# When seven expert reloads start in a fused decoder layer, with two smaller reorderings

## The edit

- The reloads of experts 1, 2 and 4 move from slots 1, 2 and 3 of the last step to slots 5, 8 and 11. The reload of expert 5 moves from slot 4 to behind the first gathered tile, those of experts 6 and 7 one step further into the first product tiles. The expert biases (`be_rows`) go ahead of the reload of expert 3 instead of behind it.
- In the last step GpSimd makes its four row marks and the chain for 1/sqrt (`pool_rstd`) before it normalises the last head's probabilities, not after. VectorE makes its row marks and the token table one slot later.
- In steps 0 and 1, the projections of the next step start at slot 4, not 2.
- The load of the cross-attention value weights is issued by ScalarE at slot 0 of step 7, not by SyncE.

```diff
@@ fill_slots
-    first = out_slots[1] if with_output else out_slots[0]
+    first = out_slots[1] if with_output else out_slots[0] + 2
@@ act_load_experts
-            if n == 1:
+            if n == 5:
                 act.wait_ge(qk_full, 4 * STEPS)
                 act.wait_ge(v_full, 2 * STEPS)
-                act.wait_ge(x_turned, 2 * STEPS)
-                act.wait_ge(c_turned, 2 * B)
                 for k in range(2):
                     act.wait_ge(split_out[k], 16 * 14)
-            if n in (1, 2, 3, 4):
-                load_expert(act, (1, 2, 4, 5)[n - 1])
+            if n in (5, 8, 11):
+                load_expert(act, {5: 1, 8: 2, 11: 4}[n])
             if n == H + 1:
-                act.wait_ge(folded, EARLY)
-                load_expert(act, 3)
-            if n == H + 2:
                 act.wait_ge(scored, head(STEPS - 1, H - 1))
                 act.wait_ge(turned, head(STEPS - 1, 13))
                 act.dma_start(be_rows[:, :, :], a["expert_bias"].rearrange("(a e) d -> a e d", a=1).broadcast_to((P, NE, D))).then_inc(be_in, 16)
+            if n == H + 2:
+                act.wait_ge(folded, EARLY)
+                load_expert(act, 3)
@@ act_step
+                if isinstance(i, int) and i == B - 1 and n == 0:
+                    act.wait_ge(qk_full, 4 * B)
+                    load_matrix(act, "cross_v")
@@ dve_step
                     if n == H - 1:
-                        dve_row_hot(dve, 0)
                         for k in range(2):
                             dve_gate(dve, EARLY - 1, k)
                     if n == H:
+                        dve_row_hot(dve, 0)
+                    if n == H + 1:
                         dve_tokens(dve, 0)
@@ pool_step
             for n in range(H):
+                if not nxt and n == H - 1:
+                    pool_row_hot(pool)
+                    pool_rstd(pool, i - 1)
                 pool_norm(pool, i, kind, n)
                 if before2 and n == end[("o", 3)] + 4:
                     pool_rstd(pool, i - 2)
-                if not nxt and n == H - 1:
-                    pool_row_hot(pool)
-                    pool_rstd(pool, i - 1)
@@ load_weights
-            if i == B - 1:
-                sp.wait_ge(qk_full, 4 * B)
-                load_matrix(sp, "cross_v")
@@ act_experts
-            act.wait_ge(index_ready, 1)
-            act.wait_ge(ends_ready, 2)
-            load_expert(act, 6)
             hi(0)
-            act.wait_ge(o_full, 2 * STEPS)
-            load_expert(act, 7)
+            act.wait_ge(x_turned, 2 * STEPS)
+            act.wait_ge(c_turned, 2 * B)
+            load_expert(act, 5)
...
                 if j == 0:
                     act_norm_rows(act, STEPS - 1)
+                    act.wait_ge(index_ready, 1)
+                    act.wait_ge(ends_ready, 2)
+                    load_expert(act, 6)
                 if j == 1:
                     act_logits(act, 6)
+                    act.wait_ge(o_full, 2 * STEPS)
+                    load_expert(act, 7)
```

## What the kernel has to compute

```python
x = _layernorm(x + self_attention(x, Wq, bq, Wk, bk, Wv, bv, Wo, bo, prior_lambda))
x = _layernorm(x + cross_attention(x, ctx_1024, Wq, Wk, Wv, Wout, b_out))   # causal: keys 0..223 matter

gate_logits = xf @ Wg.T + bg
topk_vals, topk_idx = jax.lax.top_k(gate_logits, 2)
gate_w = jax.nn.softmax(topk_vals, axis=-1)
all_out = jnp.einsum('nd,ehd->neh', xf, We) + be
sel = jnp.take_along_axis(all_out, topk_idx[:, :, None], axis=1)
x = _layernorm(x + jnp.sum(sel * gate_w[:, :, None], axis=1))
```

## The kernel as it stood

| | |
|---|---|
| time, median of 3 | 899.71 us (898.5 to 903.34) |
| span of the profiled execution | 902.6 us |
| TensorE matmul busy | 773.5 us (86%) |
| VectorE busy | 591.6 us (66%) |
| ScalarE busy | 474.1 us (53%) |
| GpSimd busy | 442.1 us (49%) |

### One profiled run, no edit

The page is one execution under the profiler, slowest core; times in us unless marked ns, Lnnn a source line. Parts: engine busy times, 40 slices in busy tenths (PEclk is TensorE's granted clock), DMA queues, the critical chain, the costliest instruction groups (busy, mean ns, idle before and its releaser), DMA issues. The chain is left out here.

```text
span 902.6 us, 19485 instructions
## 1 busy us (share of the span) xinstructions
PE 773.5 (86%) x5840; PEld 645.0 (71%) x5840; DVE 591.6 (66%) x2258; ACT 474.1 (53%) x1511; POOL 442.1 (49%) x633
## 2 busy tenths in 40 slices
PE   5788899999999999998999999998276999988720
PEld 4667788888888888887788788786254787866510
DVE  4365787777867677777877877786173556456545
ACT  4465777777676676666665665666241211112202
POOL 0144556546465363656656455463135456645512
PEclk9899999999999999999999999999577999999975
DMA  7675577876877566576565857657818744577763
GB/s 212 159 200 126 153 209 212 230 194 170 239 197 178 131 177 160 143 178 179 151 165 153 214 129 190 174 137 257 273 50 333 269 158 152 167 228 233 205 184 114
DMA packets 83385, 166.60 MB, mean 185 GB/s; under 512 B 14624, under 2 KB 39552, under 8 KB 82144
## 3 DMA queue, kind: packets, MB, share of 16 engines
q1 hardware_dynamic: 71232, 118.83, 49.6%
q10 hardware_dynamic: 5184, 24.12, 7.9%
q0 software_dynamic: 6880, 22.55, 7.7%
HBM read 75.51 MB, written 36.96 MB: 125 GB/s over the span
## 5 line engine op out<-in xcount | busy, mean ns | idle before, releaser
L885 ACT ACTIVATE probs<-probs,neg_max 112x224 f32<-112x224 f32 (+1 forms) x512 | 229.1, 451 | 90.2 <-DVE neg_max L1063 82.1
L1349 POOL TENSOR_TENSOR probs<-probs,recip 112x448 f32<-112x448 f32 x128 | 118.8, 933 | 159.8 <-DVE recip L1085 159.8
L1346 POOL TENSOR_TENSOR probs<-probs,recip 112x112 f32<-112x112 f32 (+1 forms) x256 | 114.6, 471 | 161.6 <-DVE recip L1085 161.4
L1063 DVE CUSTOM_DVE_ANT_0 probs<-score_bank,late_bias 112x224 f32<-112x224 f32 (+1 forms) x384 | 126.5, 366 | 98.7 <-PE turn_bank L681 96.4
L466 PE MATMUL proj_bank<-src_x,weights 128*128 128x224 f32 x1152 | 153.3, 284 | 7.5 <-DVE weights L864 3.8
L466 PEld LDWEIGHTS proj_bank<-src_x,weights 128*128 128x128 f32 x1152 | 140.6, 197 | 11.1 <-issue 6.2
L681 PE MATMUL turn_bank<-ident,probs 112*112 112x112 f32 x896 | 131.8, 264 | 11.4 <-ACT probs_t L897 5.8
L669 PE MATMUL score_bank<-stack 96*112 96x224 f32 (+1 forms) x512 | 99.7, 277 | 27.3 <-DMA stack<-qk 19.3
L669 PEld LDWEIGHTS score_bank<-stack 96*112 96x112 f32 x512 | 82.0, 180 | 41.1 <-DMA stack<-qk 19.6
L466 PE MATMUL proj_bank<-weights,attended 128*112 128x512 f32 x384 | 105.8, 418 | 4.3 <-DVE src_x L792 2.0
L899 DVE COPY probs_t<-turn_bank 112x448 f32<-112x448 f32 (+1 forms) x192 | 107.3, 559 | 0.0
(11 more groups left out here) (172 smaller groups left out, 1256.6 us busy)
## 6 DMA issues: line engine op xcount, KB each, us to landing
stack<-qk SPq DMA_DIRECT2D x384, 112.0 KB, 2.9
experts<-split_experts ACTq DMA_DIRECT2D x7, 2048.0 KB, 11.3
split_experts<-early_stage SPq DMA_DIRECT2D x20, 512.0 KB, 4.0
values<-values_next SPq DMA_DIRECT2D x32, 224.0 KB, 4.5
x_rows<-rows SPq DMA_DIRECT2D x16, 448.0 KB, 4.3
comb_y<-y_rows SPq DMA_DIRECT2D x16, 448.0 KB, 7.1
raw_early_stage<-in_experts ACTq DMA_DIRECT2D x20, 256.0 KB, 5.0
split_experts<-late_stage SPq DMA_DIRECT2D x8, 512.0 KB, 5.0
```

The source lines that it names most:

```text
L885: last = nc.scalar.activation(probs[:, r, qt, 0:w], probs[:, r, qt, 0:w], ACT.Exp, bias=neg_max[:, r, qt:qt + 1], scale=-1.0, accum_out=ro ...
L1063: last = nc.vector.tensor_tensor_reduce(probs[:, r, qt, 0:w], score_bank[n % 2][0:T, qt * S:qt * S + w], bias[:, qt, 0:w], -SCALE, -MASKED ...
L1346: last = nc.gpsimd.tensor_tensor(probs[:, r, qt, 0:w], probs[:, r, qt, 0:w], recip[:, r, qt:qt + 1].broadcast_to((T, w)), ALU.mult)
L1349: last = nc.gpsimd.tensor_tensor(probs[:, r], probs[:, r], recip[:, r, :].rearrange("p (a b) -> p a b", b=1).broadcast_to((T, NT, S)), ALU ...
```

## On the chip

The edit saved 2.5% of the run time.

| | before | after |
|---|---|---|
| time, median of 4 runs | 901.49 us | 878.89 us (876.48 to 880.19) |
| ratio | 1 | 0.9749 (95%: 0.971 to 0.9788) |
| span of the profiled execution | 902.6 us | 877.1 us |

What follows compares the result with a forecast made beforehand. The prediction took TensorE to bound most of the span, but not where the change acts. It summed 18 + 3 + 2 + 1 = 24 us off 899.7 us to 875.7 us; it gave no range, only a contrary case of 903 us.

Steps and rivals of the forecast that it cites:

- 18 us for a wait of TensorE: Before head 8 of the last step: nearly all of TensorE's 19.31 us wait goes, 18 us, with 1 us left.
- 3 us for its clock: At 650 to 660 us: idle time left TensorE at granted clock 0.50; with no such gap, 3 us back.
- 2 us for gathers: Before the first gathered tile: a 4.35 us wait shrinks with bias rows earlier and one reload later, 2 us.
- 1 us for the order of work on GpSimd: Last step: GpSimd's 2.83 us of row marks and root chain fill time spent waiting for VectorE, 1 us.
- zero for the projections of steps 0 and 1: Steps 0 and 1: later projections thin slots 2 and 3 but relieve a slack stretch of TensorE, zero.
- The other side: Before the gathers: piled-up reloads and bias rows return 19 us, empty early slots add 3 us: 903 us; no chance given.

## Review

### Why the prediction was right in its total, and wrong in two of its terms

The change gained 22.6 us by the medians (901.49 to 878.89 us, ratio 0.9749, interval 0.971 to 0.9788) and 25.5 us between the two profiled spans. The prediction took 24 us off 899.7 us (the median of three runs), which gives 875.7 us: 18 us for a wait of TensorE, 3 us for its clock, 2 us for gathers, 1 us for the order of work on GpSimd, and nothing for the rest.

**The main cause: the wait of TensorE before head 8 of the last step, 19.31 us, is gone.** Before, four reloads of 2,048 KB were issued in the first slots of that step, from 618 us on, while the twelve stack copies of 112 KB were being issued from 615.5 us on, and the last nine of these took 15.4 us (median) to land. Now the first reload is issued at 624.79 us, behind the last stack copy, a copy lands in 2.3 us, and head 8 starts at 625.09 us without waiting. The prediction took 18 us for this; it was 19.3. With the new places of the reloads and the bias rows alone, the stretch from the middle of step 14 to the last expert product became 18.8 us shorter, and the kernel took 886.83 us. With two of the reloads put back in slots 1 and 2, the wait was 8.04 us and the kernel took 886.65 us. So the wait grows with what is issued ahead: 0, 8.04 and 19.31 us for none, two and four reloads. The Trainium skill, "DMA: Bandwidth & Descriptors", section "Issuing engines are not separate DMA queues", says that DMAs of different engines end up on the same 16 DMA engines and interleave. The traces agree: the reloads come from ScalarE's queue and the stack copies from SyncE's, and the second still went from 2.3 to 15.4 us.

**The late start matters, the spacing little.** With four reloads back to back from slot 5 on, head 8 did not wait either. The cost was 4.49 us of VectorE waiting for a store of rows caught in the burst, and 2.2 us up to the last product; the kernel took 881.82 us.

**Wrong: 3 us for a higher clock.** The prediction held that the half clock from 650 to 660 us came from the 19 us of idle time, and that 3 us would come back without it. Part of the clock did come back: over the 34 us from head 8 on, the granted clock went from 0.67 to 0.80, and TensorE was busy 25.1 us in place of 28.3. It still fell to half, after idle times of 1.14 and 1.28 us between 625 and 629 us, and the two matmuls of head 10 took 0.72 us, as before the change. The time did not follow. From head 11 to head 12 the changed kernel was 2.1 us faster (5.00 us, not 7.13, the half clock being over). From head 8 to head 11 it was 2.2 us slower (8.06 us, not 5.87), as TensorE had to wait for VectorE and ScalarE there, which had caught up during the long wait before the change. The lead of the changed kernel was 23.4 us at head 8 and 23.2 us at the product that makes the row numbers, 33 us later. What failed is the step from a higher clock to a shorter stretch: over these 33 us it brought nothing.

**Right in size: the gathers and the order on GpSimd.** The prediction took 2 us and 1 us. From the product of the row numbers to the first expert product the lead grew from 23.2 to 28.0 us:

- 1.3 us up to the first gather. GpSimd's marks and root chain do fill time in which it waited, so its residual add behind them starts earlier beside VectorE's chain of row numbers, and the VectorE operation that it holds up took 0.85 us, not 2.17. With only the old order put back, such an operation took 2.27 us, and the stretch from the residual add in step 14 to the first expert tile was 0.8 us longer (83.30 us, not 82.48); the kernel took 880.42 us, which alone shows nothing. The 1 us was about right, for a wait of VectorE that the prediction does not name.
- 3.5 us from there to the first product, where TensorE waits 1.99 us for the first gather and not 4.35.

Over the expert tiles it lost 2.4 us again (161.18 to 163.62 us from the first bias add to the last), because the reloads of experts 5, 6 and 7 now run beside the gathers of the first tiles, with the DMA engines at 412 GB/s from 680 to 690 us:

```profile
680.00:690.00 10.00, 8.59 (x49) 6.71 (x48) 4.92 (x16) 2.07 (x4) 5.22 (x6) 1.00 1.02 412
```

With experts 6 and 7 five and seven tiles later, the slow step from the fourth to the fifth tile fell from 6.60 to 4.64 us (4.27 before the change), but later gathers waited instead and the kernel took 879.16 us. The net from the row numbers to the last tile is 2.1 us, where 3 us were forecast. The loss in the profile of the changed kernel is a mild one: in four other runs with the same three reloads beside the first tiles, the slow step took 8.87 to 9.23 us, and in each the granted clock fell to about half in it, where it stayed at 1.00 in the changed kernel.

The order on GpSimd has a price too: its marks now run beside VectorE's own marks and took 5.44 us in place of 2.83; with the old order put back they took 2.80 us. The Trainium skill, "SBUF — State Buffer", section "Who interferes with whom", says that a VectorE instruction with two SBUF inputs contends with a GpSimd instruction that reads SBUF. The trace agrees: VectorE's comparison at 650.69 us has two inputs in SBUF, and GpSimd's marks begun at 650.30 us are twice as long.

**Wrong: zero for the projections of steps 0 and 1.** The prediction saw slots 2 and 3 thinned and a slack stretch relieved, and called it even. It was 3.2 us in the pair of profiles, at GpSimd's residual add in step 2. With the projections put back at slot 2 this add came 4.1 us later and the kernel took 882.28 us; over eight profiles it started at 139.4 to 141.4 us with slot 2 and at 133.3 to 136.1 us with slot 4. Projections at slot 2 finish while the copies of the previous ones are still being moved: ScalarE waited 6.5 us (before) and 6.3 us (put back) to write `qk` until the stack copies had read it. At slot 4 that wait does not appear between 56 and 100 us. The wait stood in the profile before, under ScalarE, and the prediction read only TensorE's busy time there.

**Left out: the load of the cross-attention value weights.** The stretch with it took 78.25 and 78.42 us in the two profiles with the load on SyncE and 77.40 to 77.44 us in the six with it on ScalarE: 0.8 to 1.0 us. It was not undone alone.

**The total was right partly by luck.** The 3 us credited to the clock did not come, and 4.0 us came from two parts that were put at nothing or left out.

**The other side.** The strongest way to no gain was that the reloads, now later, pile up before the gathers and give the 19 us back there, and that the empty slots of steps 0 and 1 cost 3 us. The reloads gave back 2.4 us, and the slots gained 3.2 us.

### What to carry to other kernels

A bulk load without a near deadline should be issued behind the small copies that have one: compare the us to landing of the small ones with and without the large one beside them (2.3 and 15.4 us here). In this kernel two loads of 2,048 KB ahead cost a wait of 8 us and four cost 19 us. When the wait is gone, look for what the moved bytes now run beside, as they are not fewer. A long wait also lets the other engines catch up, so a higher clock behind it is worth something only where TensorE sets the pace. And to judge where work is placed in a stretch, read the waits of all engines there, not only the busy time of the one at the limit: 6.5 us of ScalarE waiting for a buffer were worth 3.2 and 4.1 us in two pairs of profiles.

### What the runs showed of the hardware beside that

- The granted clock can fall in one execution and not in another at nearly the same place. Call r1, r7 and r13 GpSimd's residual adds in steps 2, 8 and 14. The three profiles in which steps 0 to 2 went fastest (r1 at 133.3 to 134.0 us) show a clock of 0.79 to 0.87 from 440 to 450 us, where the changed kernel, 2 to 3 us later in its work, has 1.00. Here the run with experts 6 and 7 later, then the changed kernel, in the same windows:

```profile
440.00:445.00 5.00, 3.51 (x32) 2.78 (x31) 4.20 (x19) 3.24 (x13) 4.71 (x8) 0.84 0.69 182
445.00:450.00 5.00, 5.00 (x40) 5.00 (x39) 2.15 (x12) 2.11 (x10) 3.55 (x10) 0.81 0.16 48
```

```profile
440.00:445.00 5.00, 3.51 (x35) 2.48 (x33) 4.89 (x15) 3.76 (x12) 4.92 (x7) 1.00 0.83 200
445.00:450.00 5.00, 5.00 (x49) 4.94 (x45) 3.62 (x17) 3.07 (x12) 4.49 (x9) 1.00 0.31 94
```

  TensorE is busy 3.51 of 5 us in the first window of both. Their stretch from r7 to r13 took 233.0 to 233.5 us, not 230.75, so that r13 came at 593.36 to 593.45 us in all three and at 593.44 us in the changed kernel. What they had gained in steps 0 to 2 was gone there. Whether the earlier arrival is the reason that the clock fell was not tried.
- Five profiles of the same instructions in steps 0 to 2 differ by up to 2.8 us at r1 (133.30 to 136.12 us). A gain of 3 us is better read from stretches of the trace than from medians of four runs.
